# The order of the y copy, the hT casts and the weight splits in the expert pass of a cross-attention and experts kernel

## The diff under test

On ScalarE the y copy of the tile before (`output(t - 1)`) moves ahead of the cast of `hT_hi` (`turned_high(t)`), in every tile. In an expert's first tile the issue of the down weights' load moves ahead of the weight casts, two of these now stand ahead of the y copy, and the third between it and the cast of `hT_hi`. On VectorE the third subtraction of the weight pieces moves ahead of the one that makes `hT_lo`.

```diff
--- before.py
+++ after.py
@@ -1435,18 +1435,17 @@
 
                 def tile(t):
                     tokens_high(t + 1)
+                    output(t - 1)
                     turned_high(t)
-                    output(t - 1)
                     gated(t + 1)
 
                 def first_tile(t, e, b, more, is_first):
                     tokens_high(t + 1)
-                    split(e, b, 0, 1)
                     load_down(e)
-                    split(e, b, 1, 2)
+                    split(e, b, 0, 2)
+                    output(t - 1, is_first)
+                    split(e, b, 2, 3)
                     turned_high(t)
-                    split(e, b, 2, 3)
-                    output(t - 1, is_first)
                     split(e, b, 3, GU)
                     gated(t + 1)
                     if more:
@@ -1509,10 +1508,12 @@
                     token_rows(t + 3)
                     if e is not None:
                         split(e, b, 1, 2)
+                    if e is not None:
+                        split(e, b, 2, 3)
                     dve.wait_ge(hT_hi_done, t + 1)
                     nc.vector.tensor_tensor(hT_lo[:], hT_ps, f32(hT_hi[:]), ALU.subtract).then_inc(hT_lo_done, 1)
                     if e is not None:
-                        split(e, b, 2, GU)
+                        split(e, b, 3, GU)
 
                 dve.sem_inc(hidden_done, 1)
                 dve.sem_inc(hT_lo_done, 1)
```

## The computation

```python
# x: (4, 1024, 1024) float32; cross attention first (16 heads of 64), then the mixture of experts
x = x + _L0_xattn_ref(_layernorm(x), ctx_2048, mask, Wq, bq, Wk, bk, Wv, bv, Wo, bo, ln_gamma, ln_beta, residual_scale)
x = x + _L0_ffn_ref(_layernorm(x), gate_weight, w_gate, w_up, w_down)

# _L0_ffn_ref, with E, K, I = 64, 8, 384 and H = 1024
scores = softmax(x @ gate_weight.T)
topk_w, topk_idx = top_k(scores, K)
topk_w = topk_w / sum(topk_w)
order = argsort(topk_idx.reshape(-1))
sorted_tokens = repeat(x, K, axis=0)[order]
g = ragged_dot(sorted_tokens, w_gate, group_sizes)      # (E, H, I)
u = ragged_dot(sorted_tokens, w_up, group_sizes)        # (E, H, I)
out = ragged_dot(silu(g) * u, w_down, group_sizes)      # (E, I, H)
y = sum(out[argsort(order)].reshape(-1, K, H) * topk_w[:, :, None], axis=1)
```

## The kernel as it stood

| | |
|---|---|
| time, median of 3 runs | 6627.56 us (6616.81 to 6632.09) |
| the profiled execution: time, span | 6627.56 us, 6626.0 us |
| busy: PE, DVE, ACT, POOL | 97%, 56%, 44%, 32% of the span |
| granted TensorE clock | 0.99 of full speed |
| stretch 3000 to 3600 us: PE busy, DMA share | 581.50 us of 600, 0.69 |
| stretch 4800 to 5400 us: PE busy, DMA share | 599.53 us of 600, 0.55 |
| scattered adds of y, mean time on GpSimd | 287, 1716 ns |
| y copies on ScalarE, mean | 287, 1017 ns |
| first gate product and first up product of one tile | 4003.45 us, 4007.70 us |

### Profiler output for the unedited kernel

One profiled execution on the slowest core, in us unless ns is written; L12 is line 12 of the kernel. 1 busy time (PEld: TensorE's weight loads), 2 busy tenths in 40 slices (PEclk: granted clock), 3 DMA queues, 4 the chain that ended last, 5 costly groups with the idle time before them and its releaser, 6 DMA issues.

```text
span 6626.0 us, 106922 instructions
## 1 busy us (share of the span) xinstructions
PE 6410.5 (97%) x31978; PEld 5672.8 (86%) x31979; DVE 3697.4 (56%) x4609; ACT 2886.3 (44%) x3319; POOL 2132.4 (32%) x1887
## 2 busy tenths in 40 slices
PE   9999998999999999799999999999999999999998
PEld 7888887887888788589989898999899999999997
DVE  4443435999999799744454454443533444444444
ACT  3222224888888654333343343332422333333333
POOL 1010000000000155544444444444444444444444
PEclk9999999999999999899999999999999999999999
DMA  8754565555555677466676676665755556666666
GB/s 280 239 191 148 151 143 149 128 128 127 129 129 129 172 174 168 119 154 166 165 219 165 165 194 169 159 166 110 189 110 113 138 137 168 141 164 166 160 155 161
DMA packets 844894, 1049.62 MB, mean 158 GB/s; under 512 B 440705, under 2 KB 638081, under 8 KB 844802
## 3 DMA queue, kind: packets, MB, share of 16 engines
q0 software_dynamic: 123984, 368.70, 25.2%
q1 hardware_dynamic: 564432, 382.50, 23.5%
q10 hardware_dynamic: 156386, 297.29, 13.0%
HBM read 725.85 MB, written 322.31 MB: 158 GB/s over the span
## 4 chain that ended last, share of the span: by engine, by line
PE 36%; DMA 8%; issue 6%; POOL 2%; DVE 2%; DVEq 1%; SPq 1%; ACT 1%; another core or an unknown queue 1%; POOLq 0%; ACTq 0%
DMA out<-moe_y,moe_rec_s 4%; PE moe_ps_gate L1371 4%; PE moe_ps_y L1360 4%; PE moe_ps_y L1359 4%; PE moe_ps_y L1358 4%; PE moe_ps_gate L1372 4%; PE moe_ps_gate L1373 4%; PE moe_ps_up L1372 4%; PE moe_ps_up L1373 4%; PE moe_ps_up L1371 4%; POOL moe_tokens L1322 2%; DMA moe_tokens<-h2st,moe_rows 1%; DMA moe_rec_s<-table 1%; PE moe_ps_hT L1378 1%; DMA moe_rec_g<-table 1%
## 5 line engine op out<-in xcount | busy, mean ns | idle before, releaser
L1322 POOL DMA_INDIRECT moe_tokens<-h2st,moe_rows x1156 | 1254.1, 1085 | 1821.9 <-DVE moe_rows L1490 1550.3
L1371 PE MATMUL moe_ps_gate<-moe_gu_hi,moe_xT_hi 128*128 128x384 f32 x2288 | 797.7, 349 | 75.4 <-DVE moe_xT_lo L1484 63.4
L1503 DVE SCALAR_TENSOR_TENSOR moe_hidden<-moe_silu,moe_rec_w,moe_ps_up 128x384 f32<-128x384 f32 x286 | 175.6, 614 | 1097.7 <-PE moe_ps_up L1373 780.3
L1372 PE MATMUL moe_ps_gate<-moe_gu_lo,moe_xT_hi 128*128 128x384 f32 x2288 | 771.7, 337 | 0.0
L1373 PE MATMUL moe_ps_gate<-moe_gu_hi,moe_xT_lo 128*128 128x384 f32 x2288 | 770.6, 337 | 0.0
L1371 PE MATMUL moe_ps_up<-moe_gu_hi,moe_xT_hi 128*128 128x384 f32 x2288 | 765.7, 335 | 2.7 <-DVE moe_gu_lo L1480 2.7
L1373 PE MATMUL moe_ps_up<-moe_gu_hi,moe_xT_lo 128*128 128x384 f32 x2288 | 765.2, 334 | 0.0
L1372 PE MATMUL moe_ps_up<-moe_gu_lo,moe_xT_hi 128*128 128x384 f32 x2288 | 765.1, 334 | 0.0
L1358 PE MATMUL moe_ps_y<-moe_d_hi,moe_hT_hi 128*128 128x512 f32 x1722 | 672.6, 391 | 28.6 <-ACT moe_y L1413 27.1
L1360 PE MATMUL moe_ps_y<-moe_d_hi,moe_hT_lo 128*128 128x512 f32 x1722 | 676.4, 393 | 0.0
L1359 PE MATMUL moe_ps_y<-moe_d_lo,moe_hT_hi 128*128 128x512 f32 x1722 | 674.8, 392 | 0.0
(11 more groups left out here) (198 smaller groups left out, 13594.5 us busy)
## 6 DMA issues: line engine op xcount, KB each, us to landing
first_raw<-in_w_gate ACTq DMA_DIRECT2D x63, 1536.0 KB
first_raw<-in_w_up ACTq DMA_DIRECT2D x63, 1536.0 KB
moe_raw_d<-in_w_down ACTq DMA_DIRECT2D x63, 1536.0 KB
proj_a_raw<-in_ctxT POOLq DMA_DIRECT2D x64, 512.0 KB, 5.5
kst<-proj_o SPq DMA_DIRECT2D x256, 128.0 KB, 2.8
vst<-proj_o SPq DMA_DIRECT2D x64, 512.0 KB, 2.6
qst<-proj_o SPq DMA_DIRECT2D x256, 128.0 KB, 2.2
att_kt<-kst SPq DMA_DIRECT2D x64, 512.0 KB
```

The source lines that it names most:

```text
L1322: nc.gpsimd.indirect_dma_start(out=tokens[:, g * (H // G):(g + 1) * (H // G)], out_offset=None, in_=h2_quarters, in_offset=bass.IndirectOf ...
L1371: nc.tensor.matmul(o[:, 0:I], xT_hi[:, c], gu_hi[:, b, k, c], start=(c == 0), stop=False)
L1372: nc.tensor.matmul(o[:, 0:I], xT_hi[:, c], gu_lo[:, b, k, c], start=False, stop=False)
```

## Forecast, written ahead of the run

The prediction took TensorE to bound the expert pass. Losses of some 40 us (waits and near misses) and 27 us (late first tiles), less a quarter for adds catching up, gave +50 us: 6677 us, range 6634 to 6730.

## Timing with the edit

Slower: a run takes 0.53% more time than it did.

| | before | after |
|---|---|---|
| time, median of 5 runs | 6627.1 us (6616.81 to 6632.09) | 6655.97 us (6652.95 to 6661.41) |
| ratio, 95% interval | | 1.0053 [1.0042, 1.0064] |
| the profiled execution: time, span | 6627.56 us, 6626.0 us | 6652.08 us, 6650.5 us |
| ahead of 2860 us: PE busy | 2743.08 us | 2742.60 us |

The kernel is 28.9 us slower by these medians, and all of it arises in the expert pass. The interval of the ratio stands for 28 to 42 us; over all 19 executions of the kernel after the median is 6659.08 us. The profiled execution of the kernel after was the fastest of the 19, and that of the kernel before at the slow end of its own, so the traces may show less than the whole loss. The page of the kernel after: its span, the busy row, and the group of the first down products (busy us, mean ns of one | idle before).

A forecast was written before the change was run, and what follows sets the result against it.

The forecast's parts named there:

- Slower, because hT_lo now stands behind the late y copy: Expert pass: the hT_hi cast and hT_lo now follow a y copy late 176 times; slower by over 0.2%, chance 0.80.
- A late first tile stalls for 2 us and up to 3.7 us, 27 us in all: Expert's first tile, weight cast and subtraction between: a third of about 39 late ones lose 2 us or so, 27 us.
- An ordinary tile loses about 1 us behind a late y copy, 40 us in all: Ahead of down products: 25 waits and about as many near misses lose 0.5 to 1.0 us each, some 40 us.
- a discount of a quarter: Over the expert pass's summed losses: stalls let the next adds catch up, so a quarter is taken off, leaving +50 us.
- A weight split starts earlier: Expert pass: a weight split, like the down weights' load, starts earlier; a possible gain, given no size of its own.
- other side: Case of a faster kernel: earlier load and split, earlier y copy, most of the 25.5 us of waits gone; 6608 us.
- The two terms: Expert pass losses added in the forecast: some 40 us for waits and near misses, 27 us for late first tiles.
- No gain where the add has landed: Tiles whose add has landed: nothing lost; y copy 0.4 us earlier while GpSimd still issues gathers, so no gain.

## Review

### Why the prediction was right, and where its sum was not

**The main cause.** The change makes TensorE's down products of tile t wait, through hT_hi and hT_lo, for a y copy that itself waits for the scattered add of two tiles before to land. That add is often late: 179 of some 280 y copies in the expert pass waited for it. After the change TensorE had 58 waits ahead of down products, 59.0 us in all, and 56 of them, 55.4 us, stood behind such a late copy; before the change it was 24 waits and 25.8 us. With the adds left out of both kernels the two orders take 6558.84 and 6557.03 us, 1.8 us apart, while with them they take 6655.97 and 6627.1 us, 28.9 us apart. The kernel after was not run with its adds beside the other two; the kernel before was, and took 6645.24 us. So without the adds the order costs nothing measurable. Leaving them out takes away their traffic as well as their lateness (the DMA share falls from 0.64 to 0.40); that it is the lateness rests on the waits.

**"Slower, because hT_lo now stands behind the late y copy": right.** After the change TensorE waited for hT_lo ahead of the down products 42.8 us in 33 waits, and another 12.6 us in 23 with no releaser named, where it had waited 25.5 us in 25 for the y copy.

**"A late first tile stalls for 2 us and up to 3.7 us, 27 us in all": right in its total, in part by luck.** Waits ahead of the down products in the first tiles grew from 5.1 to 33.2 us, by 28.1. But the forecast was some 13 stalls of about 2 us, and it was seven of 3.2 to 4.5 us, 27.1 us together, and little else. With the first tile changed alone the kernel was 26.5 us slower, ratio 1.0043 [1.0026, 1.006].

**"An ordinary tile loses about 1 us behind a late y copy, 40 us in all": the length was right, the sum was not; this is the first step that failed.** In one such tile the down products began 2.04 us after the start of the 1.02 us y copy, as forecast. But over all ordinary tiles the waits ahead of the down products grew from 23.5 to 25.9 us only: there are more and shorter ones, 46 instead of 18. Their number has its own price of up to 0.26 us a wait, as products ahead of a wait and behind it run longer, so the term is worth some 10 us (2.4 + 28 x 0.26, an estimate). By itself that half is larger: with the swap made in the ordinary tiles alone these waits were 37.6 us in 51, and the kernel was 34.5 us slower, ratio 1.0053 [1.0037, 1.007]. The long stalls of the first tiles take from the ordinary ones: with the first tile changed alone, the ordinary tiles had 10.5 us of such waits, less than before. The prediction had this catching up, as a discount of a quarter, and had it too small. How much a stall changes when later adds land is not settled by these runs.

**"A weight split starts earlier" was put at nothing in the sum: the second step that failed.** The prediction names it only on its other side, where the kernel gets faster. On VectorE the third weight subtraction is now done while it waits for hT_hi, and no longer ahead of the next tile's xT_lo. Before the change 12 waits for xT_lo, 17.4 us, stood just behind a first tile, after it none, and all the waits for xT_lo fell from 24.7 to 9.3 us. Where VectorE's order alone was put back into the kernel after, they were 29.0 us, 18.3 of them behind first tiles; with the first tile changed alone, 9.6 us and none. With hT_hi and hT_lo put right behind the y copy in the first tile, which also puts the third subtraction back, the longest wait ahead of the down products fell to 1.8 us, but the waits for xT_lo rose to 23.3 us, and the kernel stayed 34.8 us slower than before. So all of TensorE's gaps together grew by just 8.8 us, from 83.2 to 92.0.

**The two terms were added: whether they add stays open.** The halves alone lost 26.5 and 34.5 us, side by side with the kernel before on one chip, and the whole change 28.9 us, on another occasion. The nearest kernel that ran beside the halves, the whole change with VectorE's order of before, lost 39.5 us, ratio 1.0055 [1.0038, 1.0072]. That is less than the 61 us of both halves. In the traces, though, the stretch from the first to the last down products grew by 10.4 and 21.3 us for the halves and by 28.0 us for the whole, which nearly adds.

**The clock was left out.** The granted clock was 0.50, that is 1.2 instead of 2.4 GHz, for 20.5 us of the expert pass before and for 54.6 us after. Each of the seven long waits stood just ahead of such a stretch or ran into it, and three down products then took 1.28 us instead of 0.68. TensorE worked 46.8 us at half clock instead of 19.7, and at 0.46 of that time lost it is worth some 12.5 us, nearly half of the 28.0 us by which the stretch grew. The Trainium skill, "TensorE: Matmul & The Clock Gate", section "Terms", prices throttled time at that time times one minus the granted share, which at half clock is half of it. The trace shows slightly less, 0.47 for down products (1.28 and 0.68 us) and 0.46 for gate products. With the first tile changed alone, TensorE's gaps were no longer than before, 82.3 and 83.2 us, but it worked 43.3 us at half clock, some 11 us lost. That is the main part of the 10.4 us by which its trace is longer; what makes up the rest of the 26.5 us between the medians stays open.

So the sum, 67 us before its discount and 50 us behind it, came out 21 us above the 28.9 us between the medians for errors that worked against each other: too much for the ordinary tiles and nothing for VectorE's gain on one side, nothing for the clock on the other. That it still fell into the range may owe something to this.

**"No gain where the add has landed": right for the y copy.** Behind y copies whose add had landed, TensorE waited ahead of the down products 3.6 us in 2 waits after and 2.8 us in 5 before. Without the adds the two orders took the same time, but as a balance: 8.5 instead of 2.6 us of waits ahead of the down products, and 7.7 instead of 15.2 us for xT_lo.

### What to carry to other kernels

Before an item is moved ahead of another on an in-order engine, look at what it waits for, not at how long it takes: here a 1.02 us copy brought a wait of up to 10 us with it, and put it in front of TensorE's operands. Price what the move does on the other engines too: one weight subtraction that VectorE did while it waited anyway took 17 us of TensorE's waits away. A long stall in one place can shorten those behind it, so count the waits of the whole pass and not of one place. And look at how long the idle pieces of TensorE are as well as at their sum: with the first tile changed alone the gaps were 82 us as before, but seven of them were over 3.2 us where none had been, and some 11 us more went to half clock.

### What was not expected of the hardware

A wait of TensorE cost up to 0.26 us beyond the gap that the trace shows (8.60 instead of 8.44 us for the products ahead, up to 4.22 instead of 4.13 us for those behind); the trace's ends of products are modelled, so where in the wait this time lies is not shown.

Half clock doesn't follow the longest gaps alone. In the kernel before, TensorE waited 3.00 us for gu_lo, the low part of a piece of the gate and up weights:

```profile
6468.20 0.69 PE L1371 MATMUL moe_ps_gate<-moe_gu_hi,moe_xT_hi 128*128 128x384 f32 x1 [3.00 <-DVE moe_gu_lo L1480]
```

and the stretch behind it (from and to, length, then PE, PEld, DVE, ACT and POOL busy, granted clock, DMA share, GB/s) was at half clock:

```profile
6468.20:6471.40 3.20, 3.20 (x10) 3.20 (x11) 3.20 (x4) 0.00 (x0) 1.11 (x1) 0.50 1.05 358
```

In the same kernel waits of 1.30 and 0.59 us with the 0.5 us of transposes between them, at 3441.6 and 3442.7 us, also stood ahead of a stretch at half clock.
